# In a convolved-attention stage, VectorE scales the finished heads before it takes the projected queries and keys, not after

### What is the reference?

```python
x = x + L0_xattn(layernorm(x), ...);  x = x + L0_ffn(layernorm(x), ...)
x = x + L1_xattn(layernorm(x), ...);  x = x + L1_ffn(layernorm(x), ...)   # the change is in L1_xattn
x = x + L2_xattn(layernorm(x), ...);  x = x + L2_ffn(layernorm(x), ...)
x = x + L3_xattn(layernorm(x), ...);  x = x + L3_ffn(layernorm(x), ...)

# L1_xattn, after q, k, v = rows @ Wq, rows @ Wk, rows @ Wv, each split into 16 heads
scores = q @ k.T / 4                       # 256 x 256 for each of 8 x 16 heads
scores = where(mask, 0, scores)
scores = conv3x3(scores, kernels[b, h])    # the kernels come from another small network
probs = softmax(where(mask, -big, scores))
out = probs @ v
```

### What does the change do?

At the end of an iteration of VectorE's list, `finish(n - 2)` now stands ahead of `take(n // 2 + 3, 0)`. Both calls occur together in the odd iterations from 3 to 25, twelve of the 34; in all others the order of the instructions is as it was. TensorE's, ScalarE's and GpSimd's lists, the waits and the data stay the same.

```diff
@@ vector engine, for n in range(QUADS + 2) @@
                     if k == 6 and ahead:
                         drop_masked(n + 1, 3)
+                if n >= 2:
+                    finish(n - 2)
                 if n > 0 and n % 2 == 1 and n // 2 + 3 < ROUNDS:
                     take(n // 2 + 3, 0)
-                if n >= 2:
-                    finish(n - 2)
```

### What did one profiled run look like?

The page is one execution under the profiler, slowest core; times in us unless marked ns, Lnnn a source line. Parts: engine busy times, 40 slices in busy tenths (PEclk is TensorE's granted clock), DMA queues, the critical chain, the costliest instruction groups (busy, mean ns, idle before and its releaser), DMA issues. The chain is left out here.

```text
span 2169.2 us, 40651 instructions
## 1 busy us (share of the span) xinstructions
PE 1808.0 (83%) x13585; PEld 1336.1 (62%) x13585; DVE 1027.3 (47%) x3515; ACT 955.3 (44%) x2468; POOL 744.6 (34%) x904
## 2 busy tenths in 40 slices
PE   6849999998679999987599979974975987897593
PEld 5746775666446666556499855652864865555493
DVE  2461223653455665643200179836445436983323
ACT  3642321342336656664233447652433444765220
POOL 1003202110166666631111245302536737531223
PEclk9959999998789999997699999975996999999597
DMA  4314213000031111100699644444776666433394
GB/s 149 118 42 136 64 45 99 25 20 10 29 59 33 43 39 33 46 4 28 256 345 340 222 111 118 103 173 137 224 169 237 175 142 132 103 83 125 115 348 130
DMA packets 171224, 260.81 MB, mean 120 GB/s; under 512 B 23056, under 2 KB 136592, under 8 KB 166928
## 3 DMA queue, kind: packets, MB, share of 16 engines
q1 hardware_dynamic: 150960, 208.65, 29.7%
q0 software_dynamic: 16704, 45.64, 9.3%
q10 hardware_dynamic: 3360, 3.93, 0.7%
HBM read 181.46 MB, written 37.75 MB: 101 GB/s over the span
## 5 line engine op out<-in xcount | busy, mean ns | idle before, releaser
L508 POOL DMA_INDIRECT weights_xg<-xn_rows,token_of x197 | 189.6, 963 | 423.3 <-DVE token_of L698 168.8
L1893 ACT ACTIVATE heads_probsT<-heads_ps_e 128x512 f32<-128x512 f32 x256 | 148.2, 597 | 67.2 <-PE heads_ps_e L1736 60.1
L2326 ACT COPY heads_probsT<-heads_ps_t 128x240 f32<-128x240 f32 x256 | 85.0, 363 | 142.3 <-PE heads_ps_t L2229 141.9
L2471 DVE CUSTOM_DVE_ANT_0 heads_mixes<-heads_ps_c,heads_mask_add 128x256 f32<-128x256 f32 x256 | 99.7, 418 | 97.3 <-PE heads_ps_c L2206 97.3
L1047 PE MATMUL experts_ps_g<-weights_w,experts_xT 128*128 x504 | 135.5, 392 | 1.8 <-issue 1.2
L1070 PE MATMUL experts_ps_y<-weights_w,experts_hT 128*128 (+1 forms) x486 | 133.2, 382 | 1.1 <-DVE experts_y L1132 1.1
L2315 ACT ACTIVATE heads_mixes<-heads_mixes,heads_least 128x256 f32<-128x256 f32 x288 | 118.9, 504 | 17.2 <-DVE heads_least L2471 17.0
L1712 PE MATMUL heads_ps_m<-heads_stackK,heads_stackQ 96*128 96x256 bf16 x512 | 99.7, 279 | 25.7 <-DMA heads_stackQ<-heads_q_pieces 10.5
L1104 ACT ACTIVATE experts_silu<-experts_ps_g 128x128 f32<-128x128 f32 (+1 forms) x165 | 53.1, 322 | 154.3 <-PE experts_ps_u L1052 81.6
L2206 PE MATMUL heads_ps_c<-heads_S,heads_band 32*32 32x512 f32 x3072 | 111.6, 611 | 0.0
L2229 PE MATMUL heads_ps_t<-ident,heads_mixes 128*128 128x128 f32 x576 | 95.9, 285 | 12.5 <-ACT heads_probsT L2326 5.1
(11 more groups left out here) (443 smaller groups left out, 4364.5 us busy)
## 6 DMA issues: line engine op xcount, KB each, us to landing
experts_w<-in_experts_dram SPq DMA_DIRECT2D x23, 2180.0 KB, 9.8
weights_w<-in_experts_dram SPq DMA_DIRECT2D x32, 768.0 KB, 6.5
weights_w<-in_experts_dram SPq DMA_DIRECT2D x14, 1536.0 KB, 18.6
y_rows<-experts_y SPq DMA_DIRECT2D x125, 128.0 KB, 2.5
heads_stackK<-heads_k_pieces SPq DMA_DIRECT2D x192, 64.0 KB, 2.7
heads_stackQ<-heads_q_pieces SPq DMA_DIRECT2D x192, 64.0 KB, 2.5
weights_w<-in_experts_dram SPq DMA_DIRECT2D x8, 1088.0 KB, 5.1
xn_rows<-xn SPq DMA_DIRECT2D x4, 2048.0 KB, 7.7
```

The lines of the kernel that those rows point to most:

```text
L508: pool.indirect_dma_start(self.xg[:, u, :], None, xn_dram, bass.IndirectOffsetOnAxis(ap=tb.token_of[:, j:j + 1], axis=0)).then_inc(self.x_ ...
L1893: act.activation(probsT[:, h, :], ps_e[:, h % 2, :], ACT.Exp).then_inc(exped, 1)
L2471: v.tensor_tensor_reduce(out=mixes[:, n % 2, at, :], in0=got, in1=mask_add[:, at, :], scale=1.0, scalar=-NEG_BIG, op0=ALU.add, op1=ALU.min ...
```

### How fast was the old version?

| what | value |
|---|---|
| time, median of 3 runs | 2169.82 us (2167.72 to 2170.91) |
| profiled execution, its own time | 2170.91 us |
| profiled execution, span | 2169.2 us |
| PE busy | 1808.0 us (83%) |
| DVE busy | 1027.3 us (47%) |
| ACT busy | 955.3 us (44%) |
| POOL busy | 744.6 us (34%) |

### What happened to the run time?

The edit cost 1.2% of the run time.

The kernel after takes 2197.53 us (median of 4 runs, 2189.98 to 2201.99), the kernel before, measured beside it, 2170.36 us (4 runs, 2167.72 to 2174.28): a ratio of 1.012, 95% interval 1.0088 to 1.0152. It is slower by about 27 us, where 20.7 us were forecast, and 1.5 us above the forecast range. The profiled execution took 2198.34 us, with a span of 2196.6 us against 2169.2.

A forecast was written before the change was run, and what follows sets the result against it. TensorE was taken to bound the stage. Twelve delays of 1.7 us, 20.4 us, about 21 us with a semaphore's passing, gave a forecast of 2190.5 us, 0.95% more, range 2184 to 2196.

The forecast's parts named there:

- TensorE bounds the stage and VectorE's own work is off the path: Whole stage: VectorE idles 2.96 us at a round's start, so its own work costs nothing unless TensorE must wait for it.
- The score waits for the take, the take for the finish, the finish for the transposes back: End of the twelve odd iterations: the change creates this chain of waits, adding 0.45 us finish and 1.01 us take.
- The score begins 1.7 us later each time, with the semaphore's passing about 21 us in all: TensorE's next score, twelve iterations: start about 815.2 instead of 813.50 us; 12 x 1.7 = 20.4 us, about 21 with semaphore.
- GpSimd's later split costs nothing: GpSimd, after the late take: split starts some 1.5 us later, but its pieces are used two iterations on.
- A changed clock could move the sum by a few us: TensorE's granted clock, in this or a later stage: a change could move the sum by a few us.
- The strongest counter-case: Transposes: ScalarE paces them and absorbs the shift, time stays at 2170 us; within 0.2% was given 4%.

### Why the prediction had the mechanism right and the size wrong

**Main cause.** VectorE's take (its last reads of a PSUM bank, for the projected queries and keys), moved behind its finish (the scaling of a round's heads, which waits for TensorE's transposes back), empties the bank later, and TensorE, which bounds this stage, stands still until it has. It idled 12 x 1.64 = 19.7 us in places where before it did not wait, and its next score began 12 x 1.80 = 21.6 us later. After six of these waits its granted clock fell from 1.00 to 0.50, that is from 2.4 to 1.2 GHz, for a stretch of the work behind the wait (in one of them the convolution took 4.66 us instead of 3.40, and the 16 matmuls of exponentials with values ahead of it 1.36 us instead of 1.07), at 1.5 us each, 9.2 us more. Together these are the 30.8 us by which the stage grew up to the last of these iterations. In the profiled execution the rest of the program was 3.4 us shorter than before (0.9 in the last step of the stage, 2.5 behind the stage), so that its span grew by 27.4 us. Shown by experiment: with the bank copied out at the old place, and VectorE's new order kept, the kernel took 2164.94 us against 2165.88 before (ratio 0.9997, 0.998 to 1.0014). With the wait kept but TensorE given twelve transposes of no use to do in it, the stage grew by 21.3 us instead of 30.8, the clock stayed at 1.00 from 640 to 960 us, and the whole was 20.3 us over the kernel before.

**TensorE bounds the stage and VectorE's own work is off the path: right.** With the bank copied out first, VectorE did a further copy of 0.69 us in each of the twelve iterations, with no effect on any iteration beyond 0.1 us.

**The score waits for the take, the take for the finish, the finish for the transposes back: right.** The Trainium skill, page "PSUM — Partial Sum Buffer", section "PSUM bank collisions raise a hardware error", asks for semaphores that guard PSUM by bank, or by bank and quadrant, and not by address. Here the score overwrites the very columns of bank 0 that the take reads, so that a guard is needed by either measure, and TensorE's 19.7 us of waiting for VectorE's last read are its price when the read comes late. No run here lets the two meet.

**The score begins 1.7 us later each time, with the semaphore's passing about 21 us in all: right.** Measured were 1.80 us and 21.6 us. The parts were 0.44 us to the finish, 0.45 for it, 1.01 for the take and 0.15 for the signal back, less the 0.25 us that lay between transposes and score before.

**GpSimd's later split costs nothing: right.** GpSimd waited 1.50 us for the take and, with the bank copied out first, still 1.23 us, with no iteration longer than before.

**A changed clock could move the sum by a few us: here the prediction failed.** It priced the twelve waits at the old speed of TensorE and named the clock only as a stray term of either sign, with no sum. It was a term of one sign, caused by the change itself, and worth 9.2 us, over two fifths of the waits' own cost. The range up to 2196 left 5.5 us for it. The profile before had what was needed to see the risk. From 640 to 960 us, where all twelve places lie, the granted clock was 1.00, so it could only fall, and TensorE was busy 305.6 of 320 us. Its longest wait there was 0.6 us, for VectorE, well under what the change would open:

```profile
PE heads_ps_s L2155 <- DVE heads_S L2450: 1.3, 2, 0.6
```

The Trainium skill, page "TensorE: Matmul & The Clock Gate", section "A second HAM failure mode: psum-queue depth-cycling", describes a kernel in which short idle times of TensorE between groups of matmuls make its clock swing between the two levels. The trace agrees: idle times of 1.64 us, each for a PSUM bank, and the lower level after six of the twelve.

**The strongest counter-case, that ScalarE and not TensorE paces the transposes and the shift is absorbed behind it, at 2170 us: it did not occur.** Nothing of the shift came back in the stage; TensorE's waits for ScalarE's copies before the transposes back stayed at about 0.3 us each.

Why these six of the twelve waits were followed by a fall is open. All twelve idle times were 1.64 us, and the same six were followed by a fall in both profiled executions. After idle times of 0.54 us (with those 16 matmuls moved ahead of the score that waits, which took 2169.54 us in one run) or 0.28 us (with the transposes of no use) there was none. So that idling brings the fall is shown; how long it must be, or what else decides, is not.

### What carries over to other kernels?

Before reordering an engine that is mostly idle, look for what its instructions release: a read that empties a PSUM bank for the busiest engine belongs ahead of anything that waits for that engine, and the price of getting it wrong is that engine's idle time in each round, read off the timeline as a chain from its last instruction back to its next. If the clock of TensorE is at its full level in the stage, add what the new idle times may cost in clock as a term of its own. If the order has to be as it is, a short copy that frees the bank, or a piece of work that doesn't depend on it put ahead of the wait, takes the loss away: a copy of 0.69 us on VectorE in each round saved all of the 30.8 us, and moving 1.0 us of matmuls into each wait saved 21.4 us.

### What did the runs show of the hardware?

The granted clock fell after idle times of TensorE of only 1.64 us in an otherwise full stage, after six of twelve. In one of the six it was 1.00 in the stretch in which the wait ended (807.2 to 808.2 us), 0.50 from 809.5 to 811.4 us, although TensorE had been busy again for over 1 us, and 1.00 once more from 812.4 us on. In all six it was at 0.50 within 1.4 us of the wait's end. So the price falls on the work behind the wait: in that one the convolution took 1.26 us longer, the 16 matmuls before it 1.36 us instead of 1.07.
